# Causal attention beside a mixture of experts: softmax sums of the diagonal blocks added on GpSimd and inverted in turned form, with PSUM banks and matmul order rearranged

## The chip, the cores and the metric

The kernel runs on one core of one Trainium2 chip. The time is the device time of that core in microseconds (us), the median of three runs. A profiled execution gives the trace; its own time stands beside the span from its first to its last instruction. PE is TensorE (matrix products), PEld its weight loads, DVE VectorE, ACT ScalarE, POOL GpSimd, SP SyncE (which issues most transfers).

## The reference

Only the attention is touched by the change. With 4 batches of 2048 tokens, 16 heads of 32 columns:

```python
xn = _layernorm(x, axis=-1)
q, k, v = jnp.split(qkv, 3, axis=1)               # qkv from xn, q and k rotated
scores = jnp.einsum('bhqd,bhkd->bhqk', q, k) / np.sqrt(HEAD_DIM)
scores = jnp.where(causal[None, None], scores, -jnp.inf)
attn = jax.nn.softmax(scores, axis=-1)
o = jnp.einsum('bhqk,bhkd->bhqd', attn, v)
s = o.transpose(0, 2, 1, 3).reshape(Bsz, Tlen, D_MODEL) @ W_out.T
g = silu(ffn(xn))                                 # 8 experts, the best 2 per token
x = x + s * g
```

## The kernel before

Five stages follow one another: `project` (layer norm, q, k, v, router logits), `route` (where each token goes), `attend`, `experts` and `combine`. Only `attend` and its plan are changed.

`attend` runs 16 iterations, one for each batch and group of four heads. The queries of an iteration are cut into 4 chunks c of 512 columns (CH), the keys into blocks kb of 128 (P). Chunk c meets 4(c+1) blocks, so an iteration has 4+8+12+16 = 40 rounds; round (c, kb) handles one key block for the four heads. The last four blocks of a chunk are its diagonal blocks: block d of them reaches only the queries from column 128d on, so its work is 512, 384, 256 and 128 columns wide. In each round the engines do this:

- **T** (L1071, with L1069 for the causal mask on diagonal blocks): PE computes the transposed scores of one head, keys on partitions and queries in columns, into one of TR PSUM banks; the row maxima go in as two more rows of the product. ACT takes the exponential (L1015) into a ring of 16 buffers `probsT`, four rounds deep.
- **S** (L1048, mask L1046): PE computes scores the other way round, for a chunk 19 rounds ahead (AHEAD), only to find the row maxima; DVE reduces each (L966) and frees one of SU banks. When a chunk's maxima are complete, four small DVE instructions and a transposition (L973 to L986) turn them, and SP writes them into the query rows.
- **V** (L1081): four products side by side, one for each head in its own 32 columns of PE, add the round before's exponentials times v into `o_psum`.
- **Z** (L1101): the same with a block of ones gives the softmax sums in `z_psum`, each repeated over the 32 rows of its head. For blocks under the diagonal POOL first adds two rounds' exponentials (L913, `prob_pairs`), and one Z of 512 columns takes both; each diagonal block has a Z of its own from `probsT`, 512, 384, 256 or 128 columns wide.

At a chunk's end ACT copies `o_psum` (Co, L1021) and `z_psum` (Cz, L1025); DVE inverts the 128x512 sums in four pieces of 128 columns (R, L991); POOL multiplies (O, L920) and SP stores (U). POOL also scatters token rows for the experts (X: a load, then indirect DMAs, L936 and L941).

The order of all this is written by `AttentionPlan`: `put(round, slot, kind, ...)` places each step, and every engine walks the same list and takes its own kinds. T and S alternate by ORDER at slots 0, 0.5, ... 3.5; V of a round stands at slot 4 of the next one, Z at slot 5. A step that must wait does so on semaphores; engines run ahead of the list where their waits allow, each in its own order. `bank_before` and `reached` give the wait for a PSUM bank: T number i waits for the exponential of T number i-3, S number i for the maximum of S number i-3.

## Time and profile before

| | |
|---|---|
| three runs | 4672.67 us median, 4665.74 to 4673.44 |
| the profiled execution | 4669.02 us, span 4667.3 us |
| mean granted clock of PE | 0.977 of full speed |
| PE busy | 4459.6 us, 96% of the span |
| DVE, ACT, POOL busy | 65%, 52%, 40% of the span |

The page cuts the span into 40 slices; `attend` fills those from the seventh to the twenty-sixth. PE is busy nine tenths or more in nearly all of them, DVE seven tenths, ACT five, POOL about five. The chain of work that ended last lies in `combine` and tells nothing of this stage, so the stage has to be read from its own rows. A matmul's busy time holds the time in which its result drains, which overlaps the next one: what a matmul costs PE is read from start to start.

### The profile page before, as it was taken

How to read it: one execution, taken by the hardware profiler on the slowest of the kernel's cores; microseconds unless marked ns; L12 is line 12 of the kernel's file. 1: busy time of each engine (PE TensorE's matmuls, PEld its weight loads, DVE VectorE, ACT ScalarE, POOL GpSimd, SP SyncE). 2: the span in 40 equal slices, each digit the busy share in tenths (PEclk: the TensorE clock that was granted, in tenths of full speed). 3: DMA queues.
4: the chain of work that ended last, by engine and by line, in shares of the span. 5: the costliest groups of instructions: out<-in, count | busy, mean ns of one | idle time of the engine just before them, and what ended most of it. 6: DMA issues, size and time to landing. Idle time of an engine off the chain costs nothing. (4 is left out here: it accounts for less than half of the span.)

```text
span 4667.3 us, 94861 instructions
## 1 busy us (share of the span) xinstructions
PE 4459.6 (96%) x28444; PEld 2942.3 (63%) x28444; DVE 3034.0 (65%) x5340; ACT 2416.8 (52%) x4831; POOL 1867.9 (40%) x1752
## 2 busy tenths in 40 slices
PE   7999977999999999999999999979999999999898
PEld 5777753445444454444444444459999999999633
DVE  4555547777776776776777777536666666666465
ACT  2222221555555555555555555556666666666411
POOL 2333342564545654555545556421111111111353
PEclk9999996999999999999999999989999999999899
DMA  4555555224333133432333322147777777777797
GB/s 175 183 184 188 189 174 116 68 70 96 94 94 85 54 89 92 94 87 61 84 94 89 94 72 66 40 165 234 234 236 234 237 235 235 234 236 237 238 333 268
DMA packets 365137, 710.37 MB, mean 152 GB/s; under 512 B 37456, under 2 KB 70352, under 8 KB 358480
## 3 DMA queue, kind: packets, MB, share of 16 engines
q1 hardware_dynamic: 292544, 529.74, 39.4%
q0 software_dynamic: 26880, 88.10, 5.6%
q10 hardware_dynamic: 45456, 89.14, 5.1%
q8 instruction: 157, 2.57, 0.2%
q14 instruction: 100, 0.82, 0.1%
HBM read 495.05 MB, written 210.76 MB: 151 GB/s over the span
## 5 line engine op out<-in xcount | busy, mean ns | idle before, releaser
L966 DVE TENSOR_REDUCE attend_piece_max<-attend_s_psum 128x1 f32<-128x512 f32 (+3 forms) x2560 | 1422.7, 602 | 596.1 <-PE attend_s_psum L1048 579.4
L1015 ACT ACTIVATE attend_probsT<-attend_t_psum 128x512 f32<-128x512 f32 (+3 forms) x2560 | 1269.9, 536 | 1038.0 <-PE attend_t_psum L1071 1001.6
L913 POOL TENSOR_TENSOR attend_prob_pairs<-attend_probsT 128x512 f32<-128x512 f32 x768 | 961.1, 1279 | 531.7 <-ACT attend_probsT L1015 530.9
L1071 PE MATMUL attend_t_psum<-attend_operands_q_rows,attend_operands_k_rows 98*128 98x512 f32 (+3 forms) x2560 | 1054.8, 414 | 11.3 <-issue 7.4
L1048 PE MATMUL attend_s_psum<-attend_operands_k_rows,attend_operands_q_rows 96*128 96x512 f32 (+3 forms) x2560 | 1041.2, 410 | 12.2 <-ACT attend_probsT L1015 10.1
L1194 DVE TENSOR_TENSOR experts_weights_part<-experts_raw,experts_weights_part 128x512 fp32r<-128x512 f32 x876 | 629.8, 751 | 158.9 <-ACT experts_weights_part L1189 141.8
L1071 PEld LDWEIGHTS attend_t_psum<-attend_operands_q_rows,attend_operands_k_rows 98*128 98x128 f32 x2560 | 499.2, 195 | 312.5 <-ACT attend_probsT L1015 183.2
L1216 POOL TENSOR_TENSOR experts_hidden_part<-experts_hidden,experts_hidden_part 128x256 fp32r<-128x256 f32 x288 | 235.4, 817 | 1074.6 <-ACT experts_hidden_part L1258 1074.6
L1081 PE MATMUL attend_o_psum<-attend_probsT,attend_operands_v_blocks 128*32 128x512 f32 (+3 forms) x5120 | 603.5, 543 | 3.3 <-issue 1.7
L1048 PEld LDWEIGHTS attend_s_psum<-attend_operands_k_rows,attend_operands_q_rows 96*128 96x128 f32 x2560 | 511.0, 200 | 73.8 <-DVE attend_piece_max L966 44.5
L1189 ACT ACTIVATE experts_weights_part<-experts_raw 128x512 fp32r<-128x512 f32 x876 | 506.2, 618 | 21.9 <-DMA experts_raw<-in_wg 20.8
L1301 PE MATMUL experts_gate_psum<-experts_xT_part,experts_weights_part 128*128 128x256 f32 x3456 | 467.7, 285 | 1.6 <-DVE experts_xT_part L1205 1.6
L1301 PE MATMUL experts_up_psum<-experts_xT_part,experts_weights_part 128*128 128x256 f32 x3456 | 462.0, 283 | 0.0
L1301 PEld LDWEIGHTS experts_gate_psum<-experts_xT_part,experts_weights_part 128*128 128x128 f32 x3456 | 439.5, 192 | 7.5 <-issue 2.0
L1301 PEld LDWEIGHTS experts_up_psum<-experts_xT_part,experts_weights_part 128*128 128x128 f32 x3456 | 435.8, 192 | 0.0
L1315 PE MATMUL experts_y_psum<-experts_weights_part,experts_hidden_part 128*128 128x512 f32 x1728 | 405.3, 390 | 0.0
L422 PE MATMUL project_qk_half<-project_xT_part,project_w_part 128*128 128x512 f32 x1536 | 375.8, 398 | 0.0
L1315 PEld LDWEIGHTS experts_y_psum<-experts_weights_part,experts_hidden_part 128*128 128x128 f32 x1728 | 319.8, 188 | 63.4
L1232 DVE TENSOR_TENSOR experts_hidden<-experts_up_psum,experts_gate 128x256 f32<-128x256 f32 x288 | 120.0, 417 | 333.3 <-ACT experts_gate L1254 333.3
L422 PEld LDWEIGHTS project_qk_half<-project_xT_part,project_w_part 128*128 128x128 f32 x1536 | 283.8, 188 | 64.6
L1069 PEld LDWEIGHTS attend_t_psum<-attend_operands_maskT,end_operands_identity_bf 128*128 128x128 bf16 x1024 | 99.8, 97 | 292.9 <-issue 174.0
L991 DVE RECIPROCAL attend_z_sum<-attend_z_sum 128x128 f32<-128x128 f32 x256 | 240.3, 941 | 55.8 <-ACT attend_z_sum L1025 55.8
(132 smaller groups left out, 4281.3 us busy)
## 6 DMA issues: line engine op xcount, KB each, us to landing
experts_raw<-in_wg SPq DMA_DIRECT2D x73, 1024.0 KB, 5.2
experts_raw<-in_wu SPq DMA_DIRECT2D x73, 1024.0 KB, 5.2
experts_raw<-in_wd SPq DMA_DIRECT2D x73, 1024.0 KB, 6.2
attend_operands_k_rows<-kT_parts SPq DMA_DIRECT2D x48, 1024.0 KB, 13.0
attend_operands_q_rows<-qT_parts SPq DMA_DIRECT2D x192, 256.0 KB, 4.8
experts_x_rows<-sorted_rows SPq DMA_DIRECT2D x73, 512.0 KB, 7.4
expert_rows<-experts_y_rows ACTq DMA_DIRECT2D x72, 512.0 KB, 7.6
qT_parts<-project_rotated_part SPq DMA_DIRECT2D x128, 256.0 KB
```

What stands on the lines that cost most here:

```text
L422: last = nc.tensor.matmul(qkp[2 * (r % 2) + h][:, :], w[w2][:, k, col:col + P], xT[n][a][:, k, :], start=m == 0, stop=m == 3 * KD - 1)
L913: nc.gpsimd.tensor_tensor(pair[:, mine % AR, :], pt[:, a % PR, :], pt[:, b % PR, :], ALU.add)\
L966: nc.vector.tensor_reduce(mx[:, s, h, t, piece:piece + 1], s_ps[i % SU][:, 0:w], AX, ALU.max).then_inc(s_used, 1)
L991: nc.vector.reciprocal(zf[:, n % 2, cols], zf[:, n % 2, cols]).then_inc(inverted, 1)
L1015: nc.scalar.activation(pt[:, i % PR, 0:w], t_ps[i % TR][:, 0:w], ACT.Exp, scale=SCALE)\
L1048: last = nc.tensor.matmul(dst[:, 0:w], qt[c][0:KQ, h, t * P:(t + 1) * P], kt[par][0:KQ, h, piece * CH:piece * CH + w], start=piece < c, st ...
L1071: nc.tensor.matmul(dst[:, 0:CH - off], kt[par][0:KM, k, kb * P:(kb + 1) * P], qt[c][0:KM, k, off:CH], start=not diag, stop=True, skip_grou ...
L1081: last = nc.tensor.matmul(o_ps[h * DH:(h + 1) * DH, off:CH], vt[par][:, kb, h * DH:(h + 1) * DH], pt[:, (n * QUAD + h) % PR, 0:CH - off], ...
L1189: nc.scalar.activation(wp[n][0][:, m, k, :], raw[:, m, k, :], ACT.Copy).then_inc(w_hi, 1)
L1194: nc.vector.tensor_tensor(wp[n][1][:, m, k, :], raw[:, m, k, :], wp[n][0][:, m, k, :].bitcast(f32), ALU.subtract).then_inc(w_lo, 1)
L1301: last = nc.tensor.matmul(dst[:, 0:BLK], wp[n][w2][:, m, k, f * P:(f + 1) * P], xT[n][a][:, k, :], start=s == 0, stop=s == 3 * KD - 1)
L1315: last = nc.tensor.matmul(yps[t][:, :], hp[n][a][:, k, t * P:(t + 1) * P], wp[n][w2][:, 2, k, :], start=k == 0 and s == 0, stop=k == KD - ...
```

## The change

The constants: `prob_pairs` becomes `prob_sums`, and there are two banks for T (TR 3 to 2) and two pairs of banks for S in place of three single ones (SU 3 to 2). ORDER becomes T S T S S T S T. The two S of a unit write the two banks of a pair, and DVE reduces them in one instruction.

On the diagonal, POOL adds what the blocks have in common: block 1 to the last 384 columns of block 0, then block 2 and block 3 onto that (a "tri", three steps of four adds, 384, 256 and 128 columns). PE then has one Z of 384 columns for it, and a "head" Z of 128 columns for the first 128 columns of block 0, in place of four Z.

The sums are no longer copied by ACT. DVE transposes `z_psum` in 32x32 blocks, inverts one column of each block (128x16), and transposes back with the column repeated. O and U come a round earlier.

```diff
-PR, AR, SU, TR = 16, 8, 3, 3
-ORDER = "TSTSTSTS"
+PR, AR, SU, TR = 16, 8, 2, 2
+ORDER = "TSTSSTST"
+TOGETHER = (2, 2, 2, 2)
...
         for c in range(CPB):
-            due += [(self.base[c] + 2 * m + 1 + 3, 0, ("pair", c, m)) for m in range(2 * c)]
-            due += [(self.base[c] + TPC * c + d + 1, 1, ("diag", c, d)) for d in range(TPC)]
+            base, tri, size = self.base[c], TPC * c, TOGETHER[c]
+            for kb in range(0, tri, size):
+                group = ("sum", c, kb, size)
+                due.append((base + kb + size + 2, 0, group))
+                adds += [(base + kb + step + 2, group, step) for step in range(size - 1)]
+            due += [(base + tri + (1 if c else 2), 1, ("head", c, tri, 1)),
+                    (base + tri + TPC + 1, 2, ("tri", c, tri, TPC))]
+            adds += [(base + tri + step + 2, ("tri", c, tri, TPC), step) for step in range(TPC - 1)]
...
-            put(end + 1, 2.5, "Cz", c)
-            for k, (r, slot) in enumerate(((1, 3.55), (2, 3.55), (3, 3.55), (4, 3.55))):
-                put(end + r, slot, "R", c, k)
-            put(end + 5, 3.7, "O", c)
-            put(end + 5, 3.8, "U", c)
+            for k, r in enumerate((2, 3, 3)):
+                put(end + r, 0.05 if k == 0 else 3.55, "R", c, k)
+            put(end + 4, 3.7, "O", c)
+            put(end + 4, 3.8, "U", c)
...
+        s_ps = [ctx.enter_context(nc.psum_tensor(f"attend_s_psum{n}", [P, 2, CH], f32)) for n in range(SU)]
...
+                        w = CH if what == "sum" else (TPC - 1 - step) * P
+                        dst = sums_of[:, (rank * QUAD + k) % AR, 0 if what == "sum" else step * P:][:, 0:w]
+                        first = dst if step else pt[:, a % PR, CH - w:CH]
+                        nc.gpsimd.tensor_tensor(dst, first, pt[:, b % PR, 0:w], ALU.add).then_inc(added, 1)
...
-                    if kind == "S":
+                    if kind == "S" and k == 1:
...
-                        dve.wait_ge(s_full, own * 2 * NS + i + 1)
-                        nc.vector.tensor_reduce(mx[:, s, h, t, piece:piece + 1], s_ps[i % SU][:, 0:w],
+                        dve.wait_ge(s_full, own * NS + n + 1)
+                        nc.vector.tensor_reduce(mx[:, s, 2 * hp:2 * hp + 2, t, piece], s_ps[n % SU][:, :, 0:w],
                                                 AX, ALU.max).then_inc(s_used, 1)
...
-                        dve.wait_ge(z_cp, own * CPB + n + 1)
-                        cols = slice(k * P, (k + 1) * P)
-                        nc.vector.reciprocal(zf[:, n % 2, cols], zf[:, n % 2, cols]).then_inc(inverted, 1)
+                            nc.vector.transpose(zt[:, :, :].rearrange("p b j -> p (b j)"), z_ps[:, :])\
+                                .then_inc(z_cp, 1)
+                        elif k == 1:
+                            dve.wait_ge(z_cp, own * CPB + n + 1)
+                            nc.vector.reciprocal(zr[:, :], zt[:, :, 0]).then_inc(inverted, 1)
...
+                            nc.vector.transpose(zf[:, n % 2, :].rearrange("p (b j) -> p b j", j=DH),
+                                                zr[:, :].rearrange("p (b o) -> p b o", o=1)
+                                                .to_broadcast([P, CH // DH, DH])).then_inc(z_back, 1)
...
-                        if p.pair_of(r) is None:
-                            reached(act, z_done, back * NZ + p.group_of(r) + 1)
-                        else:
-                            reached(act, paired, back * NA + p.pair_of(r) * QUAD + k + 1)
+                        reached(act, added, back * NA + p.add_of(r) * QUAD + k + 1)
+                        if p.head_of(r) is not None:
+                            reached(act, z_done, back * NZ + p.head_of(r) + 1)
...
-                reached(pe, s_used, own * 2 * NS + bank_before(i, SU, 2 * NS) + 1)
+                if k == 0:
+                    reached(pe, s_used, own * NS + n - SU + 1)
```

On PE, one round of chunk 3 without a mask; the numbers are the banks of T and S. Before:

```order
L1071 MATMUL attend_t_psum1<-attend_operands_q_rows3,attend_operands_k_rows0 128x512
L1048 MATMUL attend_s_psum1<-attend_operands_k_rows1,attend_operands_q_rows1 128x512
L1071 MATMUL attend_t_psum2<-attend_operands_q_rows3,attend_operands_k_rows0 128x512
L1048 MATMUL attend_s_psum2<-attend_operands_k_rows1,attend_operands_q_rows1 128x512
L1071 MATMUL attend_t_psum0<-attend_operands_q_rows3,attend_operands_k_rows0 128x512
L1048 MATMUL attend_s_psum0<-attend_operands_k_rows1,attend_operands_q_rows1 128x512
L1071 MATMUL attend_t_psum1<-attend_operands_q_rows3,attend_operands_k_rows0 128x512
L1048 MATMUL attend_s_psum1<-attend_operands_k_rows1,attend_operands_q_rows1 128x512
L1081 MATMUL attend_o_psum<-attend_probsT,attend_operands_v_blocks0 32x512 x4
```

and after, in the same round:

```order
L1100 MATMUL attend_t_psum0<-attend_operands_q_rows3,attend_operands_k_rows0 128x512
L1076 MATMUL attend_s_psum0<-attend_operands_k_rows1,attend_operands_q_rows1 128x512
L1100 MATMUL attend_t_psum1<-attend_operands_q_rows3,attend_operands_k_rows0 128x512
L1076 MATMUL attend_s_psum0<-attend_operands_k_rows1,attend_operands_q_rows1 128x512
L1076 MATMUL attend_s_psum1<-attend_operands_k_rows1,attend_operands_q_rows1 128x512
L1100 MATMUL attend_t_psum0<-attend_operands_q_rows3,attend_operands_k_rows0 128x512
L1076 MATMUL attend_s_psum1<-attend_operands_k_rows1,attend_operands_q_rows1 128x512
L1100 MATMUL attend_t_psum1<-attend_operands_q_rows3,attend_operands_k_rows0 128x512
L1110 MATMUL attend_o_psum<-attend_probsT,attend_operands_v_blocks0 32x512 x4
```

A T now comes into the bank of the T two before it, the third T of a round is the sixth product and no longer the fifth, and a pair of S is complete after the fourth and the seventh product.

On PE again, the end of round (3, 14), the third diagonal block of chunk 3, and the start of the next. Before:

```order
L1081 MATMUL attend_o_psum<-attend_probsT,attend_operands_v_blocks0 32x384 x4
L1101 MATMUL attend_z_psum<-attend_prob_pairs,attend_operands_ones 32x512 x4
L1101 MATMUL attend_z_psum<-attend_probsT,attend_operands_ones 32x384 x4
L1069 MATMUL attend_t_psum0<-attend_operands_maskT,ttend_operands_identity_bf16 128x128
L1071 MATMUL attend_t_psum0<-attend_operands_q_rows3,attend_operands_k_rows0 128x128
```

and after:

```order
L1110 MATMUL attend_o_psum<-attend_probsT,attend_operands_v_blocks0 32x384 x4
L1129 MATMUL attend_z_psum<-attend_prob_sums,attend_operands_ones 32x512 x4
L1098 MATMUL attend_t_psum0<-attend_operands_maskT,ttend_operands_identity_bf16 128x128
L1100 MATMUL attend_t_psum0<-attend_operands_q_rows3,attend_operands_k_rows0 128x128
L1076 MATMUL attend_s_psum0<-attend_operands_k_rows1,attend_operands_q_rows2 128x512
```

The Z of a diagonal block is gone here; the 384-column Z of all four stands three rounds later.

On POOL, from the last pair of chunk 1 on (REGISTER_ALU and ISA rows only set up waits). Before, the multiplication of chunk 0 and the scatter follow it:

```order
L913 TENSOR_TENSOR attend_prob_pairs<-attend_probsT 128x512
L917 REGISTER_ALU
L776 ISA
L920 TENSOR_TENSOR attend_attn_out<-attend_o_sum,attend_z_sum 128x512
L925 ISA
L925 DMA attend_xn_tile<-xn_rows 128x512
L926 REGISTER_ALU
L926 COPY attend_row_index<-kept_pos 128x2
```

and after, the adds of chunk 1's diagonal stand there as well:

```order
L937 TENSOR_TENSOR attend_prob_sums<-attend_probsT 128x512
L793 ISA
L943 TENSOR_TENSOR attend_attn_out<-attend_o_sum,attend_z_inverse 128x512
L925 REGISTER_ALU
L793 REGISTER_ALU
L937 TENSOR_TENSOR attend_prob_sums<-attend_probsT 128x384
L948 ISA
L948 DMA attend_xn_tile<-xn_rows 128x512
L949 ISA
L949 COPY attend_row_index<-kept_pos 128x2
L925 REGISTER_ALU
L937 TENSOR_TENSOR attend_prob_sums<-attend_probsT 128x384
```

Twelve adds come between that pair and the pairs of chunk 2, and the scatter's steps now stand among them.

## Rows read from the trace of the kernel before

**Rows 1.** Stretches: length us, busy of PE, PEld, DVE, ACT, POOL; PEclk, DMA, GB/s.

```profile
730.50:772.60 42.10, 40.39 (x117) 23.97 (x118) 39.40 (x83) 0.00 (x0) 3.06 (x3) 0.50 0.25 59
772.60:3060.60 2288.00, 2262.18 (x15718) 1112.07 (x15718) 1633.34 (x2986) 1314.31 (x2682) 1230.59 (x1113) 0.99 0.33 80
1490.00:1505.00 15.00, 13.53 (x86) 6.35 (x85) 8.33 (x14) 6.82 (x14) 0.00 (x0) 0.77 1.02 214
3014.00:3060.50 46.50, 42.10 (x268) 15.22 (x264) 3.39 (x4) 30.79 (x62) 33.94 (x29) 1.00 0.07 23
```

**Rows 2.** Timeline of PE, round (3, 3): start us, us, instruction.

```profile
1731.21 0.50 PE L1071 MATMUL attend_t_psum<-attend_operands_q_rows,attend_operands_k_rows 98*128 98x512 f32 x1
...
1732.73 0.40 PE L1071 MATMUL attend_t_psum<-attend_operands_q_rows,attend_operands_k_rows 98*128 98x512 f32 x1
1732.97 0.39 PE L1048 MATMUL attend_s_psum<-attend_operands_k_rows,attend_operands_q_rows 96*128 96x512 f32 x1
1733.29 1.06 PE L1081 MATMUL attend_o_psum<-attend_probsT,attend_operands_v_blocks 128*32 128x512 f32 x8
1734.28 0.50 PE L1071 MATMUL attend_t_psum<-attend_operands_q_rows,attend_operands_k_rows 98*128 98x512 f32 x1
```

**Rows 3.** Timeline of PE, rounds (3, 13) to (3, 15).

```profile
1769.59 1.06 PE L1081 MATMUL attend_o_psum<-attend_probsT,attend_operands_v_blocks 128*32 128x512 f32 x8
1770.47 1.04 PE L1101 MATMUL attend_z_psum<-attend_probsT,attend_operands_ones 128*32 128x512 f32 x8
1771.44 0.23 PE L1069 MATMUL attend_t_psum<-attend_operands_maskT,end_operands_identity_bf 128*128 128x128 bf16 x1
...
1778.20 0.61 PE L1101 MATMUL attend_z_psum<-attend_probsT,attend_operands_ones 128*32 128x256 f32 x8
1778.75 0.23 PE L1069 MATMUL attend_t_psum<-attend_operands_maskT,end_operands_identity_bf 128*128 128x128 bf16 x1
```

**Rows 4.** Timeline of PE, round (1, 1).

```profile
1654.93 0.39 PE L1071 MATMUL attend_t_psum<-attend_operands_q_rows,attend_operands_k_rows 98*128 98x512 f32 x1
1656.04 0.49 PE L1048 MATMUL attend_s_psum<-attend_operands_k_rows,attend_operands_q_rows 96*128 96x512 f32 x1 [0.72 <-ACT attend_probsT L1015]
```

**Rows 5.** Timeline of DVE, the same stretch.

```profile
1654.53 0.91 DVE L991 RECIPROCAL attend_z_sum<-attend_z_sum 128x128 f32<-128x128 f32 x1
1655.36 2.42 DVE L966 TENSOR_REDUCE attend_piece_max<-attend_s_psum 128x1 f32<-128x512 f32 x4
```

**Rows 6.** Waits in the attention, by total: us, times, longest.

```profile
PEld attend_s_psum L1048 <- DVE attend_piece_max L966: 44.5, 102, 1.2
```

**Rows 7.** Timeline of ACT, round (3, 3).

```profile
1731.76 2.07 ACT L1015 ACTIVATE attend_probsT<-attend_t_psum 128x512 f32<-128x512 f32 x4 [0.97 <-PE attend_t_psum L1071]
```

**Rows 8.** Timeline of PE, round (3, 0) of the last iteration.

```profile
3014.06 0.96 PE L1071 MATMUL attend_t_psum<-attend_operands_q_rows,attend_operands_k_rows 98*128 98x512 f32 x3
3015.33 0.50 PE L1071 MATMUL attend_t_psum<-attend_operands_q_rows,attend_operands_k_rows 98*128 98x512 f32 x1 [0.31 <-ACT attend_probsT L1015]
```

**Rows 9.** Timeline of ACT, the same round.

```profile
3014.68 2.06 ACT L1015 ACTIVATE attend_probsT<-attend_t_psum 128x512 f32<-128x512 f32 x4 [1.15 <-PE attend_t_psum L1071]
```

**Rows 10.** Groups by line and form, POOL: busy us, mean ns, idle before.

```profile
L913 POOL TENSOR_TENSOR attend_prob_pairs<-attend_probsT 128x512 f32<-128x512 f32 x768 | 961.1, 1279 | 531.7 <-ACT attend_probsT L1015 530.9
L1216 POOL TENSOR_TENSOR experts_hidden_part<-experts_hidden,experts_hidden_part 128x256 fp32r<-128x256 f32 x288 | 235.4, 817 | 1074.6 <-ACT experts_hidden_part L1258 1074.6
L936 POOL DMA_INDIRECT sorted_rows<-attend_xn_tile,attend_row_index x128 | 129.7, 1014 | 149.1 <-DMA attend_xn_tile<-xn_rows 123.6 <-issue 24.9 <-PE attend_z_psum L1101 0.3
L319 POOL TENSOR_TENSOR project_rotated_part<-project_rotated,project_rotated_part 128x512 fp32r<-128x512 f32 x64 | 82.5, 1289 | 67.4 <-ACT project_rotated_part L340 67.4
```

**Rows 11.** Groups by line and form, DVE.

```profile
L966 DVE TENSOR_REDUCE attend_piece_max<-attend_s_psum 128x1 f32<-128x512 f32 x1792 | 1111.7, 681 | 379.0 <-PE attend_s_psum L1048 376.2
L991 DVE RECIPROCAL attend_z_sum<-attend_z_sum 128x128 f32<-128x128 f32 x256 | 240.3, 941 | 55.8 <-ACT attend_z_sum L1025 55.8
L966 DVE TENSOR_REDUCE attend_piece_max<-attend_s_psum 128x1 f32<-128x128 f32 x256 | 70.9, 284 | 67.7 <-PE attend_s_psum L1048 66.3 <-issue 0.2
```

More of the change, by code:

```diff
@@ L659, in __init__ @@
         self.NZ = len(self.groups)
-        self.pairs = [g for g in self.groups if g[0] == "pair"]
-        self.NA = len(self.pairs) * QUAD
+        adds.sort(key=lambda g: g[0])
+        self.adds = [g[1:] for g in adds]
+        self.NA = len(self.adds) * QUAD
+        self.summed = [g for g in self.groups if g[0] != "head"]
         at = {}
@@ L681, in __init__ @@
             put(r, 5, "Z", n)
-        for p, (_, c, m) in enumerate(self.pairs):
+        for n, (r, _, _) in enumerate(adds):
             for h in range(QUAD):
-                put(self.base[c] + 2 * m + 2, h + 0.5, "A", p, h)
+                put(r, h + 0.5, "A", n, h)
         for c in range(CPB):
@@ L704, in part, with add_of, head_of, add_after @@
         return [item for item in self.body if item[1] in kept]
-    def group_of(self, r):
+    def add_of(self, r):
         c, kb = self.rounds[r]
-        full = kb < TPC * c
-        return self.groups.index(("pair", c, kb // 2) if full else ("diag", c, kb - TPC * c))
-    def pair_of(self, r):
+        group = next(g for g in self.summed if g[1] == c and g[2] <= kb < g[2] + g[3])
+        return self.adds.index((group, max(0, kb - group[2] - 1)))
+    def head_of(self, r):
         c, kb = self.rounds[r]
-        return self.pairs.index(("pair", c, kb // 2)) if kb < TPC * c else None
+        return self.groups.index(("head", c, kb, 1)) if kb == TPC * c else None
+    def add_after(self, group):
+        return max(n for n, (g, _) in enumerate(self.adds) if g == group)
 class AttentionOperands:
@@ L1021, in run @@
                         nc.scalar.activation(of[:, n % 2, :], o_ps[:, :], ACT.Copy).then_inc(o_cp, 1)
-                    elif kind == "Cz":
-                        act.wait_ge(z_done, own * NZ + 1 + max(
-                            g for g, group in enumerate(p.groups) if group[1] == n))
-                        nc.scalar.activation(zf[:, n % 2, :], z_ps[:, :], ACT.Copy).then_inc(z_cp, 1)
             iterations(act, run)
@@ L1091, in run @@
                             reached(pe, z_cp, own * CPB + c)
-                        if what == "pair":
-                            mine = p.pairs.index(p.groups[n]) * QUAD
-                            pe.wait_ge(paired, own * NA + mine + QUAD)
+                        if what != "head":
+                            pe.wait_ge(added, own * NA + (p.add_after(p.groups[n]) + 1) * QUAD)
+                            rank = p.summed.index(p.groups[n])
                         for h in range(QUAD):
-                            if what == "pair":
-                                off, src = 0, pair[:, (mine + h) % AR, :]
-                            else:
-                                off = m * P
-                                src = pt[:, ((p.base[c] + TPC * c + m) * QUAD + h) % PR, :]
-                            last = nc.tensor.matmul(z_ps[h * DH:(h + 1) * DH, off:CH], ones[:, :],
-                                                    src[:, 0:CH - off], start=first, stop=final,
+                            if what == "head":
+                                lo, hi, src = 0, P, pt[:, ((p.base[c] + TPC * c) * QUAD + h) % PR, :]
+                            else:
+                                lo, hi, src = (0 if what == "sum" else P), CH, sums_of[:, (rank * QUAD + h) % AR, :]
+                            last = nc.tensor.matmul(z_ps[h * DH:(h + 1) * DH, lo:hi], ones[:, :],
+                                                    src[:, 0:hi - lo], start=first, stop=final,
                                                     skip_group_check=True)
```

55 lines of the change are left out of this document (30 added, 25 removed).

## The prediction

> **What bounds the kernel now.** I read the shares of the engines first, then the forty slices, and left the chain of waits aside, since it ends in the last stage. In the stretch where T, S, V and Z all run, PE is busy 2262 of 2288 us at a granted clock of 0.99 [rows 1], and DVE, ACT and POOL 1633, 1314 and 1231. So attention is bound by PE, and what counts is how far apart PE's products start, not how long each is shown busy. The timeline of a plain round shows it: T and the S behind it start 0.24 us apart, V takes 0.99 us up to the next T [rows 2], and the round takes 3.07 us with no gap. The rest of the reading asks where PE waits all the same: once per iteration for DVE [rows 4, 5], and in the last iteration, where no S are left, for ACT in every round [rows 8].
>
> **Part by part: sums on the diagonal.** With a 512-column Z behind it, V to the next T takes 1771.44 - 1769.59 = 1.85 us [rows 3], without one 0.99 [rows 2]: a 512-column Z costs 0.86 us. From its own start to the next T it takes 0.97, so 0.11 of such a distance is the turn to the next product; the 256-column Z costs 1778.75 - 1778.20 - 0.11 = 0.44 [rows 3]. The Z of 384 and 128 columns have successors of their own width in other rounds. Each chunk loses 0.86 + 0.44 = 1.30 us, and 16 iterations of 4 chunks lose 83 us. If the turn went with each Z it would be 0.97 + 0.55, 97 us in all; nothing, if PE were not the limit.
>
> **S in pairs.** DVE's reduction costs 681 ns for 512 columns and 284 for 128 [rows 11], 1.03 ns a column over some 0.15 us; a pair of 512 should take 0.68 + 0.53 = 1.21 us. Two pairs per round are 2.4 us, less than even a short round of 2.5 (the last diagonal round's 2.96 without its Z of 0.44, an estimate from the slots it shares with rows 3). The wait that goes: in round (1, 1) the last S starts at 1656.04, while its T started at 1654.93 [rows 4], 0.87 us later than the 0.24 of rows 2. DVE had just done the four small instructions of chunk 2's maxima and then a reciprocal of 0.91 before the reductions [rows 5]. The reciprocal leaves, the four stay, and a pair is free later than a single bank was: by the durations above I reckon 0.35 us left of the 0.87. That gives 15 x 0.5 = 8 us (in the first iteration this place is not reached late), and 4 more for smaller waits of this kind. Bounds: nothing, and all 44.5 us that weight loads of S wait for DVE [rows 6], much of which is hidden under running products. I take -12. In the stretch of first scores DVE is busy 39.40 of 42.10 us [rows 1]; four reductions in a row take 2.42 [rows 5], so 0.58 apart, of which 0.53 are columns: 38 pairs spare some 0.05 each, -2, between 0 and -6 (38 x 0.15).
>
> **T with two banks.** A T now waits for the exponential of the T two before it. In a plain round ACT starts 0.55 us after the first T and does four in 2.07 [rows 2, 7], the last some 0.60 long, so about 0.49 apart: they end at 1.15, 1.64, 2.13 and 2.62. A T that waited started 0.05 after the end it waited for (3014.68 + 0.60 against 3015.33 [rows 8, 9]), and shows 0.50 in place of 0.40, since its weights were not loaded under the product before: 0.1 more. In the order T S T S S T S T the weights of the third T would load from 1.05 and it would start at 1.28: released at 1.20, it starts at 1.30. The fourth would load at 1.53; it is released at 1.69 and starts at 1.79 in place of 1.76. So 0.03 us, in the 15 rounds of an iteration where T is full and S has no mask (masked products take longer and leave ACT ahead): 15 x 15 x 0.035 = +8. At worst both waits are paid in full with their weight loads, 0.15 + 0.1 = 0.25 a round, +56; at best nothing. I take the first, as rows 8 show the same wait and its price. The new order is what makes it small: with TSTSTSTS the third T would load at 0.8.
>
> **The last iteration.** Its last 19 rounds have no S. There the fourth T waits for the first exponential already: it starts 1.27 after the first [rows 8]. Now the third waits for that, and the fourth for the next exponential, 0.49 later: 19 x 0.49 = +9, between +3 (narrow rounds wait less) and +12.
>
> **What is hidden.** ACT loses a copy and DVE four reciprocals of 0.94 a chunk [rows 11] for two transpositions and an inversion of 16 columns; no row has a 512-column transposition. Even if both took as long as the four reciprocals, DVE would have no more to do than now, and the sums are wanted only a round later. POOL gains 12 adds a chunk. For an add of two inputs the rows have 1.279 and 1.289 us at 512 columns and 0.817 at 256 [rows 10], 1.84 ns a column; the new ones would take 1.04, 0.81 and 0.57, four each, 9.7 us a chunk, 620 in all. POOL then has 1850 us to do in some 2210, where it had 532 idle us before pairs alone [rows 10]. Nothing waits for it as long as it meets its two due times: Z of the "tri" a round after the last add, and ACT, which reuses a buffer two rounds after an add. The GPSIMD Engine Reference of the Trainium skill (3.1, Elementwise) puts such an add at about 2.6 cycles an element; my estimate from that page is 2.2 ns a column and 0.72 us for 256, where the row has 0.817 for another add of that width. By the page POOL would have 60 us less to do; the sum here stays on the rows.
>
> **The sum.** -83 - 12 - 2 + 8 + 9 = -80 us. The profiled execution took 4669.0 us, 3.7 below the median of the runs, so 4589 for its like and 4593 for the median.
>
> **Rivals.** *Two banks for T are too few* (12%). The waits are paid in full, +56 in place of +8: 4641. For it: PE runs through the weight load that waits, and ACT is tied to T by 0.55 us [rows 2, 7]. Against: rows 8 price it. *POOL falls behind, slower* (6%). Its place is the end of chunk 3 and chunk 0, 8 diagonal blocks in a row, 24 adds with a scatter among them (four indirect DMAs of 1.01 [rows 10]). From the first exponentials of chunk 3's second diagonal block to the Z of chunk 0 there are nine rounds, about 9 x 3.07 - 1.15 = 26.5 us. POOL keeps up while an add costs less than (26.5 - 4) / 24 = 0.94 us on average; I have 0.81. If narrow adds cost as much as wide ones, 1.28, it is 24 x 1.28 + 4 - 26.5 = 8.2 us late in each of 15 iterations, +123: 4716. The 256-column row speaks against it. *The clock gives it back, no change* (5%). In 15 us the granted clock was 0.77 [rows 1], so 6.9 us at 1.2 GHz in place of 2.4, which costs 3.5; 23 more such stretches, one or two an iteration, would eat the gain: 4673. Short waits for banks would have to cause them. Against it: in the last iteration PE waits 0.31 us for a bank in each round [rows 8] at a granted clock of 1.00 [rows 1]. The Trainium skill (TensorE: Matmul & The Clock Gate, "A second HAM failure mode: psum-queue depth-cycling") has a kernel whose cycling through PSUM banks makes the clock go to and fro; by that page this rival would be the likelier one, and the row of the last iteration disagrees. *More goes than I count* (4%): all of the waits of S and 97 us, 4545 to 4565.
>
> **How the numbers follow.** My case has 73%, and its own range is 4575 to 4615 (a round's 0.035 against 0.1 on one side, the bounds of S on the other). Ranged over the cases, 8 in 10 lie from 4568 to 4650. About 0.2%, 9 us, is what a measurement of this kernel can tell from no change. Faster by more: my case, the first rival and the last, and little else, 91%; within it, 3%; slower 6%.
>
> **What would show it.** Right: Z has 64 x 4 products of 384 and 128 columns and none of 256; a plain round still takes about 3.1 us; round (1, 1) no longer has a 0.87 us hole; the iteration shrinks by 5 to 6 us; the last iteration's rounds grow by half a microsecond. Wrong: plain rounds of 3.3 us or more (T banks), waits of Z or of the exponentials for POOL's adds, adds of 128 columns near a microsecond, or more stretches at the lower clock.

## The result

Over 20 runs of each the changed kernel took 4676.57 us (median, 4670.65 to 4693.18), the kernel before 4665.65 (4657.61 to 4675.61): a ratio of 1.0025, 95% interval 1.0017 to 1.0033. So it is slower by a quarter of a per cent, 11 us, where 80 us less were forecast and the range ended at 4650.

The page of the kernel after, first the span and the busy times, then two lines of the forty slices:

```profile
core 0: 4671.8 us, clock 0.969
PE 4406.6 (94%) x27420; PEld 2907.2 (62%) x27420; DVE 2911.7 (62%) x3996; ACT 2420.9 (52%) x4767; POOL 2402.1 (51%) x2520
POOL 2333343777777777777777777731111111111354
PEclk9999996999999999999999999989999999999999
```

PE is busy 53 us less than before (4459.6) and DVE 122, POOL has 534 us more to do, and the span is still 4.5 us longer. Work that left PE has come back as idle time. The table shows where, from the starts of T in rounds 0 to 39, median over iterations 1 to 14 of one profiled execution each:

| us per iteration | before | after |
|---|---|---|
| whole iteration | 142.27 | 143.39 |
| from V to the next T, in the 39 rounds but (1, 2) | 52.67 | 47.51 |
| from T to V, in the same rounds | 86.41 | 86.34 |
| round (1, 2) | 3.19 | 9.54 |

The other 39 rounds together lose 5.2 us, as forecast. Round (1, 2) alone takes 6.35 us more, in iterations 1 to 15; 95 us of the kernel lie there. The timeline of DVE at that place, iteration 4 (start us, us, instruction):

```profile
1365.74 0.20 DVE L995 TENSOR_REDUCE attend_row_max<-attend_piece_max 128x16 f32<-128x48 f32 x1
1365.98 5.58 DVE L1001 TENSOR_SCALAR attend_neg_max_parts<-attend_row_max 128x16 fp32r<-128x16 f32 x1
1371.59 0.18 DVE L1003 SCALAR_TENSOR_TENSOR attend_neg_max_parts<-attend_row_max,attend_neg_max_parts 128x16 fp32r<-128x16 f32 x1
1372.00 2.33 DVE L988 TENSOR_REDUCE attend_piece_max<-attend_s_psum 128x2 f32<-128x1024 f32 x2
```

A multiplication of 16 columns by -1 (L1001), one of the four small steps that end a chunk's maxima, takes 5.58 us. In the kernel before each of its 64 instances took 0.17, and nothing of it was changed. The timeline of POOL at the same place:

```profile
1360.59 0.97 POOL L964 DMA_INDIRECT sorted_rows<-attend_zero_rows,attend_pad_index  x1 [0.30 <-issue]
1361.59 3.78 POOL L937 TENSOR_TENSOR attend_prob_sums<-attend_prob_sums,attend_probsT 128x256 f32<-128x256 f32 x7
1365.34 1.27 POOL L943 TENSOR_TENSOR attend_attn_out<-attend_o_sum,attend_z_inverse 128x512 f32<-128x512 f32 x1
1366.58 4.94 POOL L937 TENSOR_TENSOR attend_prob_sums<-attend_probsT 128x512 f32<-128x512 f32 x4
1379.38 5.00 POOL L937 TENSOR_TENSOR attend_prob_sums<-attend_probsT 128x512 f32<-128x512 f32 x4 [7.87 <-ACT attend_probsT L1047]
```

Behind a scatter POOL works without a pause for 10 us: the last adds of chunk 0's "tri", O, four adds. The first pause comes at 1366.58 + 4.94 = 1371.52; DVE's instruction ends at 1371.56. And PE:

```profile
1368.55 0.50 PE L1100 MATMUL attend_t_psum<-attend_operands_q_rows,attend_operands_k_rows 98*128 98x512 f32 x1
1373.26 0.80 PE L1076 MATMUL attend_s_psum<-attend_operands_k_rows,attend_operands_q_rows 96*128 96x512 f32 x1 [4.21 <-DVE attend_piece_max L988]
1373.86 0.63 PE L1100 MATMUL attend_t_psum<-attend_operands_q_rows,attend_operands_k_rows 98*128 98x512 f32 x1
1374.28 1.05 PE L1076 MATMUL attend_s_psum<-attend_operands_k_rows,attend_operands_q_rows 96*128 96x512 f32 x2
1376.55 1.61 PE L1110 MATMUL attend_o_psum<-attend_probsT,attend_operands_v_blocks 128*32 128x512 f32 x8
```

S waits for the reductions that stand behind the multiplication in DVE's list, and T stands behind S in PE's. So the next exponentials come late, and POOL, whose four adds are done, waits 7.87 us for ACT. The stall makes this pause longer but does not bring it about: in the kernel with both instructions replaced, below, POOL pauses behind the same four adds too, for 1.38 us. The first S comes 4.71 us after its T in place of 0.34, 4.4 lost. Then products start 0.42 apart in place of 0.24 (1373.86 to 1374.28), and V takes 1.61 in place of 1.06 [rows 2]; the stretch row behind it says why (columns as in [rows 1]):

```profile
1371.00:1378.00 7.00, 4.74 (x15) 2.32 (x15) 6.26 (x8) 1.79 (x3) 0.52 (x1) 0.52 1.12 247
```

After the 4.4 us in which PE did nothing the granted clock is 0.52, so nearly all of it at 1.2 GHz; this adds the other 2.0 of the 6.35.

### The profile page after: what moved, and what is told of

Its sections match the earlier page's. It is cut to its first block and busy times, and to the rows that moved or that the text cites. A ratio compares the mean times of both kernels' runs of the same rounds, so it can differ in the third digit from the quotient of the medians.

```text
span 4671.8 us, 91701 instructions
## 1 busy us (share of the span) xinstructions
PE 4406.6 (94%) x27420; PEld 2907.2 (62%) x27420; DVE 2911.7 (62%) x3996; ACT 2420.9 (52%) x4767; POOL 2402.1 (51%) x2520
## 5 line engine op out<-in xcount | busy, mean ns | idle before, releaser
L1047 ACT ACTIVATE attend_probsT<-attend_t_psum 128x512 f32<-128x512 f32 (+3 forms) x2560 | 1295.3, 533 | 1042.7 <-PE attend_t_psum L1100 953.3
L988 DVE TENSOR_REDUCE attend_piece_max<-attend_s_psum 128x2 f32<-128x1024 f32 (+3 forms) x1280 | 1315.2, 1060 | 690.8 <-PE attend_s_psum L1076 687.6
L937 POOL TENSOR_TENSOR attend_prob_sums<-attend_probsT 128x512 f32<-128x512 f32 (+1 forms) x1024 | 1210.1, 1210 | 528.6 <-ACT attend_probsT L1047 527.8
L1100 PE MATMUL attend_t_psum<-attend_operands_q_rows,attend_operands_k_rows 98*128 98x512 f32 (+3 forms) x2560 | 1077.4, 422 | 6.3 <-ACT attend_probsT L1047 6.1
L1076 PE MATMUL attend_s_psum<-attend_operands_k_rows,attend_operands_q_rows 96*128 96x512 f32 (+3 forms) x2560 | 962.8, 413 | 66.5 <-DVE attend_piece_max L988 64.1
L937 POOL TENSOR_TENSOR attend_prob_sums<-attend_prob_sums,attend_probsT 128x256 f32<-128x256 f32 (+1 forms) x512 | 287.6, 592 | 7.4 <-ACT attend_probsT L1047 5.4
L312 POOL TENSOR_TENSOR project_rotated<-project_rope_products 128x512 f32<-128x512 f32 x64 | 82.8, 1294 | 369.1 <-DVE project_rope_products L288 282.3
```

The source lines that it names most:

```text
L937: nc.gpsimd.tensor_tensor(dst, first, pt[:, b % PR, 0:w], ALU.add).then_inc(added, 1)
L988: nc.vector.tensor_reduce(mx[:, s, 2 * hp:2 * hp + 2, t, piece], s_ps[n % SU][:, :, 0:w], AX, ALU.max).then_inc(s_used, 1)
L1047: nc.scalar.activation(pt[:, i % PR, 0:w], t_ps[i % TR][:, 0:w], ACT.Exp, scale=SCALE)\
L1076: last = nc.tensor.matmul(dst[:, 0:w], qt[c][0:KQ, h, t * P:(t + 1) * P], kt[par][0:KQ, h, piece * CH:piece * CH + w], start=piece < c, st ...
L1100: nc.tensor.matmul(dst[:, 0:CH - off], kt[par][0:KM, k, kb * P:(kb + 1) * P], qt[c][0:KM, k, off:CH], start=not diag, stop=True, skip_grou ...
```

## The experiments

In the first batch two theories stood against each other: POOL's unbroken work keeps DVE's small instruction out, or two pairs of banks for S are too few and the long instruction is only where it shows.

**One small instruction replaced.**

```diff
-nc.vector.tensor_scalar(high, top, -1.0, None, ALU.mult).then_inc(m_hi, 1)
+nc.vector.tensor_reduce(high, mx[:, s, :, :, 0:c + 1], AX, ALU.max, negate=True).then_inc(m_hi, 1)
```

> The changed kernel, with DVE's multiply by -1 (128x16) replaced by a reduction of the same maxima with the sign turned. Theory (POOL's adds lock the multiply out): the 5.58 us instruction becomes 0.2 us, round (1, 2) falls from 9.54 to about 3.2 us, the half-clock stretch behind it goes, an iteration takes 137.0 us in place of 143.4; round (3, 2) keeps its 0.44 us, since the instruction with two inputs stays. Time 4677 - 15 x 6.3 = 4582, 4574 to 4592. Rival (two pairs of banks are too few, and S waits because DVE has too much to do in this place): the reductions come as late as now, the hole of 4.4 us in round (1, 2) stays, 4665 to 4685.

Measured: 4678.47 us, ratio to before 1.0030 (1.0019 to 1.0042), nothing gained. By the expectation that speaks for the rival; the timeline of DVE says otherwise:

```profile
1373.18 0.20 DVE L1001 TENSOR_REDUCE attend_neg_max_parts<-attend_piece_max 128x16 fp32r<-128x48 f32 x1
1373.42 5.34 DVE L1004 SCALAR_TENSOR_TENSOR attend_neg_max_parts<-attend_row_max,attend_neg_max_parts 128x16 fp32r<-128x16 f32 x1
```

The reduction takes 0.20 at the same place, and the next instruction, with two inputs from SBUF, is held in its stead, 0.24 us later and 0.24 shorter. It was a mistake to price this instruction by its longest instance so far, 1.23 us: it had not stood at this place.

**Both replaced.** The multiplication is replaced as above; the difference too becomes a reduction, a sum over pairs with the sign turned, and `top` lies beside `high` for it.

```diff
-nc.vector.scalar_tensor_tensor(out=low, in0=top, scalar=-1.0, in1=high.bitcast(f32), ...)
...
+both = mneg[:, s, 0:3:2, :, :].bitcast(f32).rearrange("p j h t -> p h t j")
...
+nc.vector.tensor_reduce(low, both, AX, ALU.add, negate=True)
```

> The changed kernel, with both small DVE instructions that read SBUF beside POOL replaced by reductions: the multiply as in the kernel with one replaced, and the difference of two inputs as a sum over pairs with the sign turned. Theory: also the 0.44 us of round (3, 2) go, 15 x 0.44 = 7 us more: 4575, 4566 to 4586, an iteration of 136.6 us. If only the multiply matters, as with one replaced: 4582. Rival (two pairs are too few): 4665 to 4685.

Measured: 4575.80 us, ratio 0.9804 (0.9790 to 0.9817), an iteration 136.58, round (1, 2) 3.10, round (3, 2) 3.11 in place of 3.46. The banks are those of the changed kernel, so two pairs are not too few. The same four steps of DVE, now 0.9 us in all:

```profile
1353.56 0.20 DVE L994 TENSOR_REDUCE attend_neg_max_parts<-attend_piece_max 128x16 f32<-128x48 f32 x1
1353.68 0.19 DVE L998 TENSOR_REDUCE attend_neg_max_parts<-attend_piece_max 128x16 fp32r<-128x48 f32 x1
1353.98 0.19 DVE L1004 TENSOR_REDUCE attend_neg_max_parts<-attend_neg_max_parts 128x16 fp32r<-128x32 f32 x1
1354.28 0.21 DVE L1008 STREAM_TRANSPOSE attend_neg_max_turned<-attend_neg_max_parts 128x32 f32<-128x32 f32 x1
```

**The wait by itself, first probe.**

> The whole computation is left out; the kernel only times one small DVE instruction of 128x16 (five kinds) that is issued about 0.7 us after POOL has begun 0, 1, 2, 4 or 8 adds of 128x512 one behind the other, and 4 adds each of which waits for the one before. Theory (DVE's multiply is locked out of SBUF while POOL's adds follow one another): the multiply by a constant from SBUF takes 0.17 us with no add, and with N adds ends with the last of them, so about 1.28 N - 0.7: 0.6, 1.9, 4.4, 9.5 us; the instruction with two inputs from SBUF waits for at most the add that runs, 0.2 to 1.3 us whatever N (1.23 us is its longest in the changed kernel); the reduction, the transposition and the multiply out of PSUM stay at 0.17 to 0.25. Rival one (the rule read as: the second waits until the running instruction of the first ends): the multiply takes at most 1.3 us for every N. Rival two (the 5.58 us of the multiply in the changed kernel are a wait for something else, not for POOL): 0.17 us in all cases. The four adds with waits between them tell whether a short gap lets the multiply in (at most 1.3 us) or not (4.4 us).

Measured, with the instruction begun 0.72 us after its case's start: the multiplication took 0.18 us with no add, then 0.66, 0.56, 0.57 and 0.57 with 1, 2, 4 and 8 adds, and 0.57 with four adds apart; the instruction with two inputs the same; the reduction 0.22, the transposition 0.21, the multiplication out of PSUM 0.17 throughout. So the kind of instruction is as expected, and the length of the train is not: between the first add and the second DVE was let in each time. My theory missed here, and it could not explain 5.58 us in the kernel. Something in the kernel's train had to differ.

**Second probe.** What stands ahead of the kernel's long train is a scatter.

> The whole computation is left out; as in the first probe a small DVE instruction of 128x16 (the multiply, then the one with two inputs) meets a train of POOL's adds, but now at different places of the train, and with an indirect DMA of POOL (a scatter of 128 rows) ahead of the train or not. In the first probe both waited for the running add alone (0.56 us), in the kernel the multiply waited for five instructions (5.58 us). Theory one (the train must follow a scatter without a pause, as in the kernel, where the scatter, 12 narrow adds, the multiply of O and four adds follow one another): without the scatter the wait ends with the running add, at most 1.3 us, wherever in the train it begins; with it, it lasts to the end of the train, about 9, 8, 7 and 4.5 us for a begin in the first, second, third and sixth add, and about 5.5 us in the train made as in the kernel. Theory two (the place decides: the first add of a train lets DVE in behind it, later ones do not): a begin in the third or fifth add waits for the end, 7.5 and 5 us, with or without the scatter. Theory three (the narrow adds and the multiply ahead decide): only the train made as in the kernel gives over 1.3 us, without the scatter too. Where POOL waits for its own last add once, DVE should be let in at that place by all three.

Timeline of DVE, the multiplication (L159) without a scatter, which began 0.7, 2.2 and 4.3 us behind the case's start, in the first, second and fourth add (the adds take 1.22 each, so the places lie earlier than expected):

```profile
55.62 0.68 DVE L159 TENSOR_SCALAR probe_neg_max<-probe_row_max 128x16 f32<-128x16 f32 x1
67.14 0.35 DVE L159 TENSOR_SCALAR probe_neg_max<-probe_row_max 128x16 f32<-128x16 f32 x1
79.26 0.62 DVE L159 TENSOR_SCALAR probe_neg_max<-probe_row_max 128x16 f32<-128x16 f32 x1
```

and behind a scatter, begun at 1.4, 2.9 and 5.0 us, just ahead of the first add, in the first and in the third; then the second of these again with one wait of POOL for its own first add, and with one for its second:

```profile
98.24 10.11 DVE L159 TENSOR_SCALAR probe_neg_max<-probe_row_max 128x16 f32<-128x16 f32 x1
111.37 8.66 DVE L159 TENSOR_SCALAR probe_neg_max<-probe_row_max 128x16 f32<-128x16 f32 x1
125.21 6.50 DVE L159 TENSOR_SCALAR probe_neg_max<-probe_row_max 128x16 f32<-128x16 f32 x1
134.74 0.17 DVE L159 TENSOR_SCALAR probe_neg_max<-probe_row_max 128x16 f32<-128x16 f32 x1
146.55 1.36 DVE L159 TENSOR_SCALAR probe_neg_max<-probe_row_max 128x16 f32<-128x16 f32 x1
```

The timeline of POOL for the first of the five:

```profile
97.51 1.00 POOL L128 DMA_INDIRECT sorted_rows<-probe_first,probe_row_index  x1 [0.89 <-DVEq L153]
98.54 9.78 POOL L138 TENSOR_TENSOR probe_pool_sum<-probe_first,probe_second 128x512 f32<-128x512 f32 x8
```

The adds end at 108.32 and the multiplication, begun 0.30 us ahead of them, at 108.35. Theory one holds at every place; the instruction with two inputs gave 10.10, 8.67, 6.50, 0.17 and 1.37. The place and the narrow adds decide nothing: the train made as in the kernel let DVE in after 0.81 us without a scatter, held it 6.71 us with one, and 1.84 us with one wait of POOL behind its multiplication.

**In the kernel, one wait of POOL.** Nothing of DVE's is touched.

```diff
 nc.gpsimd.tensor_tensor(ot[:, n % 2, :], of[:, n % 2, :], zf[:, n % 2, :], ALU.mult).then_inc(ot_done, 1)
+pool.wait_ge(ot_done, own * CPB + n + 1)
```

> The changed kernel with one more wait: POOL waits for the end of its multiplication O before its next add, four times an iteration; DVE's instructions and all their order stay. Theory (DVE is refused as long as POOL's instructions follow without a pause): DVE's multiply is let in when O ends, 0.65 us after its begin, in place of 5.58; the hole of round (1, 2) goes, an iteration takes 137.0 us, 4582, 4574 to 4592. Rival (such a pause of some 0.08 us does not let it in, or the wait is for something else than POOL): 4665 to 4685.

Measured: 4581.83 us, ratio 0.9817 (0.9802 to 0.9833), an iteration 136.97. POOL, then DVE:

```profile
1347.97 1.27 POOL L943 TENSOR_TENSOR attend_attn_out<-attend_o_sum,attend_z_inverse 128x512 f32<-128x512 f32 x1
1349.48 3.77 POOL L937 TENSOR_TENSOR attend_prob_sums<-attend_probsT 128x512 f32<-128x512 f32 x3 [0.23 <-POOL attend_attn_out L943]
```

```profile
1348.61 0.67 DVE L1002 TENSOR_SCALAR attend_neg_max_parts<-attend_row_max 128x16 fp32r<-128x16 f32 x1
1349.31 0.17 DVE L1004 SCALAR_TENSOR_TENSOR attend_neg_max_parts<-attend_row_max,attend_neg_max_parts 128x16 fp32r<-128x16 f32 x1
```

A pause of 0.23 us on POOL, four times an iteration, is worth 95 us: DVE is let in as O ends, at 1349.24.

The run also settles a rival that the changed kernel leaves open, that DVE waits for the scatter's data to land. In the changed kernel the last scatter, issued at 1360.59, lands at 1371.52, just as DVE is let in. Here it lands at 1354.27, 5 us after DVE was let in, and in the second probe the scatter issued at 97.51 landed at 100.27, while DVE was held to 108.35. So the landing is not what lets DVE in.

**In the kernel, the scatter moved.** POOL's and DVE's arithmetic stays.

```diff
-for r, phase in ((0, 0), (3, 1), (8, 3)):
+for r, phase in ((0, 0), (7, 1), (9, 3)):
```

> The changed kernel with POOL's scatter in the eighth round of each ten in place of the fourth (and its wait for the end in the tenth in place of the ninth); POOL's adds and DVE's instructions stay as they are. Theory (the scatter ahead of the unbroken train from round 3 to round 6 is what makes the multiply wait for the train's end): the multiply of chunk 2 waits for one running instruction, at most 1.3 us; the hole of round (1, 2) goes or keeps 0.3 us, 137.0 to 137.3 us an iteration, 4574 to 4592. Rival (in the kernel the length of the train alone decides): 4665 to 4685.

Measured: 4602.43 us, ratio 0.9867 (0.9850 to 0.9883), an iteration 138.31. DVE in round (1, 1) to (1, 2):

```profile
1357.57 1.04 DVE L1001 TENSOR_SCALAR attend_neg_max_parts<-attend_row_max 128x16 fp32r<-128x16 f32 x1
1358.64 1.20 DVE L1003 SCALAR_TENSOR_TENSOR attend_neg_max_parts<-attend_row_max,attend_neg_max_parts 128x16 fp32r<-128x16 f32 x1
```

Three quarters of the loss go with the place of the scatter, and each of the two instructions waits for one of POOL's. Without the scatter ahead of them POOL's adds also come earlier, and POOL waits 0.71 us for ACT just ahead of the four, so this run does not separate the scatter from the pause; the probes do. The rest is a miss of the expectation: I had counted one such wait, and there are two, 1.9 us more than undisturbed, of which 1.38 show in round (1, 2).

**What else has this effect.**

> The whole computation is left out. In the second probe DVE's multiply, begun in the third of 8 adds, waited for the running add without a scatter ahead of the train and to the end of the train (8.66 us) with one. Here it begins at that place each time, behind different things of POOL: nothing, a plain DMA load, a copy of one column, a scatter of 128 rows, the same with a wait of POOL for its end, the same with a copy behind it that POOL waits for, and a scatter of 16 rows. Theory (a DMA whose descriptors POOL writes leaves it out of step until it next waits for itself): nothing and copy at most 1.3 us, load and both scatters to the end, 7 to 9 us; the scatter that POOL waits for, and the one with a copy waited for behind it, at most 1.3. Rival (only the indirect DMA does it): the plain load too is at most 1.3. Behind a scatter the instruction with two inputs from SBUF and a copy of 16 columns (which like the multiply has one input from SBUF) should wait to the end, 7 to 9 us, the reduction, the transposition, the multiply out of PSUM and the reciprocal of 16 columns stay at 0.17 to 0.25; a reciprocal that waits would be new.

Measured for the multiplication, in the order of the expectation: nothing ahead 0.95 us, a plain load that POOL issues 8.20, a copy 1.00, a scatter 8.83, the scatter waited for 0.17 (POOL had not begun its adds yet), a copy behind the scatter and waited for 0.78, a scatter of 16 rows 8.59. Behind a scatter: two inputs 8.69, a copy 8.67 (0.85 without), the reduction 0.22, the transposition 0.21, the multiplication out of PSUM 0.17, the reciprocal 0.25. Each as the theory had it, the plain load included.

**The terms of the sum.** With DVE out of POOL's way the other terms can be tested. First the order of before with the new banks:

```diff
-ORDER = "TSTSSTST"
+ORDER = "TSTSTSTS"
```

> The kernel with both small instructions as reductions, and the order of before, T S T S T S T S, with two banks for T and two pairs for S. Theory (the working of the prediction): the third T's weights would load at 0.8 us of the round and its bank comes free at 1.20, so it is 0.2 to 0.25 us late, and the fourth, which loads at 1.53 and is released at 1.69, as late as now: 15 plain rounds times 0.2 to 0.25 by 15 iterations, 45 to 56 us more than 4576: 4615 to 4635. Rival (PE finds other work in the wait, or the fourth T then no longer waits): 4576 to 4590.

Measured: 4645.77 us, ratio 0.9960 (0.9945 to 0.9975), 70 us more than with the new order. PE in round (3, 3):

```profile
1722.85 0.50 PE L1100 MATMUL attend_t_psum<-attend_operands_q_rows,attend_operands_k_rows 98*128 98x512 f32 x1
...
1723.66 0.40 PE L1076 MATMUL attend_s_psum<-attend_operands_k_rows,attend_operands_q_rows 96*128 96x512 f32 x1
1724.04 0.50 PE L1100 MATMUL attend_t_psum<-attend_operands_q_rows,attend_operands_k_rows 98*128 98x512 f32 x1
```

The third T comes 0.38 after the S ahead of it, and the round's products take 2.33 us in place of 2.10. The 0.23 is as worked out; the time is past the expected range because the rounds with a mask lose 0.13 to 0.24 too ((2, 4), (3, 4), (3, 6)) and the last iteration 4.4, which I had left at nothing.

Then the old banks and the old order, with the rest of the change and both reductions. S is written, waited for and reduced singly again, as before; of the edit only the constants are shown:

```diff
-PR, AR, SU, TR = 16, 8, 2, 2
-ORDER = "TSTSSTST"
+PR, AR, SU, TR = 16, 8, 3, 3
+ORDER = "TSTSTSTS"
...
```

> The kernel with both small instructions as reductions, with the banks and the order of before: three single banks for S, three for T, T S T S T S T S. By the prediction the banks and the order are worth +3 us in sum (-12 for the waits of S, -2 for the first scores, +8 for T in plain rounds, +9 in the last iteration): 4573. Since the reciprocal of 0.91 us that made most of the hole in round (1, 1) is gone too, the waits of S that are left without pairs may be smaller than 12: 4560 to 4576. Rival (pairs are what keeps DVE in time beside its other work): over 4585.

Measured: 4570.97 us, ratio 0.9799 (0.9785 to 0.9814), the lowest median of all, though its interval overlaps that of the kernel with pairs. An iteration takes 137.05, 0.47 more than with pairs and the new order; the last takes 126.78 in place of 136.65. So pairs and the new order gain 0.47 x 15 = 7 us, lose 10 in the last iteration and 2.8 in the first scores: +6, where the four terms of the prediction come to +3. The two medians differ by 4.8. In this kernel the banks and the order of before were no worse.

Last, four rounds in one sum in chunk 1:

```diff
-TOGETHER = (2, 2, 2, 2)
+TOGETHER = (2, 4, 2, 2)
```

> The kernel with both small instructions as reductions, and in chunk 1 the exponentials of four rounds in one sum in place of two sums of two: POOL has four adds of 512 columns more in an iteration, 5.1 us, PE one Z of 512 columns less. If POOL has room: 16 x 0.86 = 14 us less, 4562 (4556 to 4572). Rival (POOL comes late at the end of chunk 1 or ACT waits for a buffer): as now or slower, 4576 to 4600.

Measured: 4581.97 us, ratio 0.9819 (0.9806 to 0.9833), no gain. Waits by total (us, times, longest), this kernel and then the one it is made from:

```profile
PEld attend_z_psum L1129 <- POOL attend_prob_sums L936: 61.7, 95, 1.7
```

```profile
PEld attend_z_psum L1129 <- POOL attend_prob_sums L936: 21.8, 82, 1.2
```

The Z that is spared in round (1, 4), 0.85 us, comes back twice over as waits of Z of a "tri" for POOL: that Z starts 1.86 us after V in round (2, 1) and 1.43 in round (1, 1), in place of 0.88.

## Why the prediction was wrong

**The step that failed** is the one under "what is hidden": "Nothing waits for it as long as it meets its two due times." POOL nearly met both, and this is not where the time went: weight loads of Z wait for POOL 21.7 us in all and ACT 39.7 (4.8 and 2.3 before), but in the kernel with both replaced, 101 us faster, they wait as long, 21.8 and 45.9. There was a third that could wait for POOL, with no semaphore between the two: an instruction of DVE that reads SBUF in the manner POOL's adds do. I weighed POOL's 620 us by whether POOL has the time, and not by whom it meets while it has none to spare. The rows held the hint only in part: [rows 10] show POOL idle for 532 us ahead of its adds and the scatters standing among them, and the two small instructions never overlapped an add of POOL's in the kernel before. In the changed kernel the new adds of chunk 0's "tri" and O, now a round earlier, stand between the scatter and the four adds without a pause, and the end of chunk 2's maxima falls among them.

The Trainium skill (SBUF — State Buffer, "Who interferes with whom") has a rule that would have led there: POOL and two kinds of DVE instructions, a copy or `tensor_scalar` that takes its one input through both ports, and any with two inputs from SBUF, share a pair of ports, and the second to come is blocked until the first has finished, while `tensor_reduce` never contends. The probes agree on the kinds: 0.57 us for the multiplication and for two inputs, 0.22 for the reduction. On the duration they agree only as long as POOL has issued no DMA: 0.35 to 1.00 us, to the end of the running add. Behind a load or a scatter the runs differ from the rule, 5.58 us in the kernel and up to 10.11 in the probe, to the end of the train. By the rule alone I would have written a rival of at most 1.3 us for each of the two instructions, as the kernel with the scatter moved shows it: 1.38 us an iteration, 21 us of the 80.

**The rivals.** The clock's rival named the right amount, 4673, and the wrong cause: the clock does fall in each iteration, behind the 4.4 us in which PE is idle, not from short waits for banks, and its share is 2.0 of the 6.35 us. With the 4.4 us gone the fall goes too (granted clock 0.978 over the span with both replaced). POOL late was the right engine and the wrong waiter. Two banks for T are enough: a plain round takes 3.10 us, and the 3.3 that the first rival needs came only with the old order (3.33 in round (3, 3)).

**The terms**, as the kernel with both replaced shows them against before:

| term | forecast us | measured us | from |
|---|---|---|---|
| Z of the diagonal | -83 | -83 | V to the next T, -5.16 x 16 |
| waits of S | -12 | -12 | rounds (1, 1), (1, 2), (1, 3), (3, 1): -0.83 x 15 |
| T in the plain rounds | +8 | +5 | the other 11 plain rounds: +0.30 x 15 |
| the last iteration | +9 | +10 | 136.65 against 126.78 with the old banks |
| first scores | -2 | +3 | 44.7 against 42.0 us from the first S to the first T |
| iterations of before longer than their median | none | -12 | 18.8 us above 15 x 142.27 before, 6.8 above 15 x 136.58 now |
| DVE held by POOL, in the changed kernel alone | none | +101 | 4676.57 against 4575.80 |

Without the last row the forecast is -80 and the measured terms come to -89; the kernel with both replaced is 90.6 below the runs of before beside it, and its 4575.80 lies at the edge of the likeliest case's range. What takes it past -80 is the row before the last, which the prediction did not count; the five terms that it did count come to -77.

Of that row: before, the first iteration took 146.50 us, two took 147.05 and 147.07, and four 143.3 to 143.6; of the new ones only the first is longer. Apart from the first, the surplus of before lies in round (0, 1) of iterations 3, 5, 7, 9, 11 and 13, where PE stands still 0.9 to 1.5 us ahead of a T; the stretch with a clock of 0.77 in [rows 1] is the one of iteration 5. What PE waits for there the trace does not show, and no run takes it apart.

The narrow adds were cheaper than forecast, 1.00, 0.73 and 0.45 us against 1.04, 0.81 and 0.57, so 540 us in all and not 620; the pair of 512 takes 1.22, forecast 1.21. (The estimate of 0.72 us for 256 columns in the prediction is not 256 x 2.2 ns alone: it holds some 0.15 us more, which is what 1.279 us for 512 columns leaves.)

PE in a plain round of the kernel after, for [rows 2]:

```profile
1733.08 0.50 PE L1100 MATMUL attend_t_psum<-attend_operands_q_rows,attend_operands_k_rows 98*128 98x512 f32 x1
...
1734.36 0.42 PE L1100 MATMUL attend_t_psum<-attend_operands_q_rows,attend_operands_k_rows 98*128 98x512 f32 x1
...
1734.84 0.42 PE L1100 MATMUL attend_t_psum<-attend_operands_q_rows,attend_operands_k_rows 98*128 98x512 f32 x1
1735.19 1.07 PE L1110 MATMUL attend_o_psum<-attend_probsT,attend_operands_v_blocks 128*32 128x512 f32 x8
1736.19 0.50 PE L1100 MATMUL attend_t_psum<-attend_operands_q_rows,attend_operands_k_rows 98*128 98x512 f32 x1
```

The third T stands at 1.28 and the fourth at 1.76, V at 2.11 in place of 2.08. The weights of the two load at 1.19 and 1.68, where the exponentials release them, as worked out; but neither T starts late by it. Both show 0.42 in place of 0.40, and the 0.03 comes between the fourth T and V. The 11 plain rounds give 0.30 us an iteration, where 15 rounds of 0.035 were counted.

The first scores missed in sign. DVE is busy 36.34 us there in place of 39.40, so pairs spare its fixed cost, and a little more than counted; but it is idle 5.8 us longer, 13.5 in place of 5.9 waiting for PE's S, since it begins a pair only when PE has written both. With pairs and the old order the stretch takes 44.7 us as well, with the old banks 41.9: the pairs do it, and not the order.

What also stays open: why a DMA that POOL has issued has this effect on the adds behind it. The runs show that it has it, that it lasts as long as POOL does not pause, and that one wait for its own last instruction ends it.

## What to carry to other kernels

Before work is moved to GpSimd, list what VectorE does at the same time: here, at 16 columns, instructions with two inputs from SBUF and multiplications or copies from SBUF were held by GpSimd's adds, while reductions, transpositions and a multiplication out of PSUM were not, and both small ones on the critical path could be written as reductions. Behind a DMA that GpSimd issues give it one wait for its own work before a long run of adds. In a trace, look for an instruction far above its usual duration (here 5.58 us for 0.17) and for the other engine's pause at which it ends.

## What was not expected of the hardware

- Behind a plain load, or a scatter of 16 or 128 rows, that POOL issues, DVE's multiplication, copy and two-input instruction of 16 columns wait for the end of all eight adds of POOL (8.20 to 8.83 us for a begin 2.9 us behind the case's start), without one for the running add (0.35 to 1.00 us).
- A pause of POOL of 0.08 to 0.23 us, made by a wait for its own last instruction, lets DVE in; eight adds without such a wait, at full rate, behind a DMA do not.
- A reciprocal of 16 columns from SBUF (0.25 us) is not held, though a multiplication and a copy of the same columns are.
